# Softmax sums of four cross-attention layers: the exponentials folded on GpSimd, summed on VectorE in a later place

**Trace summary.** One profiled execution on the slowest core, in us unless ns is written; L12 is line 12 of the kernel. 1 busy time (PEld: TensorE's weight loads), 2 busy tenths in 40 slices (PEclk: granted clock), 3 DMA queues, 4 the chain that ended last, 5 costly groups with the idle time before them and its releaser, 6 DMA issues.

```text
span 1020.3 us, 16703 instructions
## 1 busy us (share of the span) xinstructions
PE 822.5 (81%) x5142; PEld 671.9 (66%) x5142; DVE 589.1 (58%) x1482; ACT 443.0 (43%) x1053; POOL 387.2 (38%) x385
## 2 busy tenths in 40 slices
PE   5989998899978968389758887499899983389991
PEld 2768885899966754246637676377667762388981
DVE  3078884355517964212369998633388987255444
ACT  3655554666635535123535443132456640143430
POOL 1324442111113464726434444510334430657741
PEclk9999997999999976789969998699979995599996
DMA  9520000000012000134400000000000010422314
GB/s 303 170 83 1 0 1 1 1 0 0 1 63 93 1 1 29 41 89 145 152 17 2 0 0 1 0 2 0 0 1 1 1 32 11 38 77 74 104 58 135
DMA packets 32279, 44.08 MB, mean 43 GB/s; under 512 B 3826, under 2 KB 24596, under 8 KB 31458
## 3 DMA queue, kind: packets, MB, share of 16 engines
q1 hardware_dynamic: 27618, 35.38, 10.9%
q0 software_dynamic: 4608, 8.02, 3.4%
HBM read 29.61 MB, written 15.25 MB: 44 GB/s over the span
## 4 chain that ended last, share of the span: by engine, by line
PE 52%; issue 16%; DVE 14%; POOL 7%; ACT 6%; DMA 2%; DVEq 0%; SPq 0%; POOLq 0%; ACTq 0%
PE PS L613 7%; PE PS L535 5%; PE PS L584 4%; PE PS L890 4%; PE PS L747 3%; PE PS L593 2%; POOL slots L1389 2%; POOL PR L1288 2%; PE PS L826 2%; PE PS L726 2%; PE PS L727 2%; PE PS L725 2%; PE PS L880 2%; PE PS L736 2%; PE PS L874 2%
## 5 line engine op out<-in xcount | busy, mean ns | idle before, releaser
L1288 POOL TENSOR_TENSOR PR<-PR,RI 128x616 f32<-128x616 f32 (+1 forms) x112 | 136.8, 1221 | 240.6 <-DVE RI L1544 240.6
L613 PE MATMUL PS<-VW,PT 128*128 128x128 f32 (+5 forms) x1120 | 155.2, 287 | 26.1 <-DVE ST L1500 15.6
L613 PEld LDWEIGHTS PS<-VW,PT 128*128 128x128 f32 (+2 forms) x1120 | 137.3, 195 | 48.1 <-issue 18.9
L1023 ACT ACTIVATE PT<-PS 128x512 f32<-128x512 f32 x112 | 66.8, 596 | 142.2 <-PE PS L598 142.1
L1516 DVE TENSOR_REDUCE MX<-PS 128x8 f32<-128x616 f32 (+1 forms) x112 | 89.0, 794 | 66.9 <-PE PS L584 57.8
L1877 DVE TENSOR_TENSOR HS<-PS,GS 128x384 f32<-128x384 f32 (+2 forms) x80 | 42.4, 530 | 106.1 <-ACT GS L1157 106.1
L584 PE MATMUL PS<-G,XTB 128*128 (+3 forms) x320 | 101.0, 441 | 3.3 <-DVE PR L1527 3.2
L1533 DVE TENSOR_REDUCE RS<-PR 128x8 f32<-128x616 f32 (+1 forms) x112 | 88.7, 792 | 10.1 <-ACT PR L1031 6.3
L1031 ACT ACTIVATE PR<-PR 128x616 f32<-128x616 f32 (+1 forms) x112 | 81.1, 724 | 27.6 <-DVE PR L1527 20.7
L584 PEld LDWEIGHTS PS<-G,XTB 128*128 128x128 f32 x320 | 55.6, 195 | 44.1 <-issue 41.7
L1779 DVE SCALAR_TENSOR_TENSOR HS<-PS,W,GS 128x128 f32<-128x128 f32 x144 | 41.6, 345 | 56.9 <-ACT GS L1096 56.9
(11 more groups left out here) (242 smaller groups left out, 1740.9 us busy)
## 6 DMA issues: line engine op xcount, KB each, us to landing
WS<-in_ew SPq DMA_DIRECT2D x8, 768.0 KB, 4.5
made<-XS SPq DMA_DIRECT2D x2, 2048.0 KB, 21.0
AW<-in_aw SPq DMA_DIRECT2D x2, 2048.0 KB, 7.6
RW<-made SPq DMA_DIRECT2D x16, 256.0 KB, 5.0
WS<-in_ew SPq DMA_DIRECT2D x8, 384.0 KB, 3.2
slots<-XS SPq DMA_DIRECT2D x1, 2064.0 KB, 14.2
XS<-slots SPq DMA_DIRECT2D x8, 258.0 KB, 3.0
AW<-in_aw SPq DMA_DIRECT2D x2, 1024.0 KB, 10.0
```

What stands on the lines that cost most here:

```text
L613: op = mm(acc, PT[0:m, c, :], VW[0:m, batch_of(t), hf * 5 + c, :], start=(hf == 0 and c == 0), stop=end)
L1023: A(PT[:, 0:4, :], PS[:, 4, :].rearrange("p (c n) -> p c n", n=P), ACT.Copy).then_inc(pte_ready, 1)
L1288: g.tensor_tensor(p, p, RI[:, q, :].unsqueeze(2).to_broadcast([P, 8, KEYS[l]]), ALU.mult).then_inc(prob_ready, 1)
```

**Old kernel.**

- median of three runs: 1028.46 us (1023.66 to 1028.71)
- the profiled execution: 1022.36 us, span 1020.3 us

**Reference program.**

```python
x = x + _L0_xattn_ref(_layernorm(x, axis=-1), ctx_768, ...)      # and so for L1, L2, L3
# inside, for each layer:
    attn = jax.nn.softmax(jnp.einsum('bqhc,bkhc->bhqk', q, k), axis=-1)
    out = jnp.einsum('bhqk,bkhc->bqhc', attn, v).reshape(B, Tq, h * C)
    return out @ Wo + bo
```

**Patch.** GpSimd gets a step `fold`: after the exponentials of a unit it adds the second half of each head's columns to the first half and writes 39 columns a head to a new buffer FD. With 78 keys that is one instruction; with 77 keys it adds 38 columns to 38 and copies the odd one. VectorE's sum reads these 39 columns and waits for the fold. GpSimd's order becomes fold of a unit, then normalisation of the unit before it. On VectorE the subtraction now follows the maximum directly, and the sum of the unit before comes after it.

```diff
--- before.py
+++ after.py
@@ -162,6 +162,7 @@
         MX = sb("MX", [P, 2, 8])
         RS = sb("RS", [P, 2, 8])
         RI = sb("RI", [P, 2, 8])
+        FD = sb("FD", [P, 2, 8 * KMAX // 2])
         OT = sb("OT", [P, 2, D])
         O6 = sb("O6", [P, 2, 6])
         O2 = sb("O2", [P, 2, 2])
@@ -219,6 +220,7 @@
         q_ready, qtb_ready = sem("q_ready"), sem("qtb_ready")
         score_ready, max_ready, sub_ready, exp_ready = sem("score_ready"), sem("max_ready"), sem("sub_ready"), sem("exp_ready")
         sum_ready, inv_ready, prob_ready = sem("sum_ready"), sem("inv_ready"), sem("prob_ready")
+        fold_ready = sem("fold_ready")
         pt_ready, pte_ready, out_ready, upd_done = sem("pt_ready"), sem("pte_ready"), sem("out_ready"), sem("upd_done")
         pte_last = sem("pte_last")
         o_chain, o_eps, o_rstd = sem("o_chain"), sem("o_eps"), sem("o_rstd")
@@ -260,6 +262,10 @@
         def keys_of(b):
 
             return G[:, 0:B * GROUP3].rearrange("p (b n) -> p b n", b=B)[:, b, :]
+
+        def fold_view(q):
+
+            return FD[:, q, :].rearrange("p (h k) -> p h k", h=8)
 
         def prview(l, i):
             return PR[:, i, 0:8 * KEYS[l]].rearrange("p (h k) -> p h k", k=KEYS[l])
@@ -1287,6 +1293,19 @@
                     p = prview(l, ph * H + hf)
                     g.tensor_tensor(p, p, RI[:, q, :].unsqueeze(2).to_broadcast([P, 8, KEYS[l]]), ALU.mult).then_inc(prob_ready, 1)
 
+                def fold(t, ph, hf):
+
+                    u = t * H + hf
+                    q = (ph * H + hf) % 2
+                    p, f = prview(l, ph * H + hf), fold_view(q)
+                    n = KEYS[l] // 2
+                    pool.wait_ge(exp_ready, u0 + u + 1)
+                    if l == 2:
+                        g.tensor_tensor(f, p[:, :, 0:n], p[:, :, n:2 * n], ALU.add).then_inc(fold_ready, 1)
+                        return
+                    g.tensor_tensor(f[:, :, 0:n], p[:, :, 0:n], p[:, :, n + 1:2 * n + 1], ALU.add)
+                    g.tensor_copy(f[:, :, n], p[:, :, n]).then_inc(fold_ready, 1)
+
                 def o_pow(t, par):
 
                     pool.wait_ge(o_eps, t + 1)
@@ -1296,8 +1315,13 @@
                     if l == 2 and not (isinstance(t, int) and t <= lag):
                         o_pow(t - lag - 1, (ph + 1) % 2)
                     for hf in range(H):
-                        normalise(t, ph, hf)
+                        fold(t, ph, hf)
+                        if hf:
+                            normalise(t, ph, hf - 1)
+                        elif not (isinstance(t, int) and t == 0):
+                            normalise(t - 1, before_by(l, ph, 1), H - 1)
                 in_groups(pool, l, body)
+                normalise(T - 1, GROUP[l] - 1, H - 1)
                 powers(2 * l + 1, 0)
                 if l == 2:
                     for t in range(T - lag - 1, T):
@@ -1529,8 +1553,8 @@
 
                 def total(t, ph, hf):
                     u, q = t * H + hf, (ph * H + hf) % 2
-                    dve.wait_ge(exp_ready, u0 + u + 1)
-                    v.tensor_reduce(RS[:, q, :], prview(l, ph * H + hf), AX.X, ALU.add).then_inc(sum_ready, 1)
+                    dve.wait_ge(fold_ready, u0 + u + 1)
+                    v.tensor_reduce(RS[:, q, :], fold_view(q), AX.X, ALU.add).then_inc(sum_ready, 1)
 
                 def invert(t, ph, hf):
                     u, q = t * H + hf, (ph * H + hf) % 2
@@ -1575,9 +1599,9 @@
                     for hf in range(H):
                         before_ = (t, ph, hf - 1) if hf else (t - 1, before_by(l, ph, 1), H - 1)
                         largest(t, ph, hf)
+                        shift(t, ph, hf)
                         if hf or not first:
                             total(*before_)
-                        shift(t, ph, hf)
                         if l == 2 and hf == H - 1 and updating:
                             end_update(done, before_by(l, ph, lag + 1) % 2)
                         if hf or not first:
```

**After the run.** Change in run time: +3.3%.

The changed kernel takes 1061.77 us (median; 1057.92 to 1063.42) where the kernel before took 1028.59 us in the same series: 3.3% slower, ratio 1.0328 with a 95% interval of 1.0283 to 1.0373. The profiled execution took 1063.2 us, its span is 1061.3 us, 41.0 us more than before. (The profiled execution of before lies at the fast end of its runs, so the two spans differ by more than the 33 us between the medians.

A forecast was written before the change was run, and what follows sets the result against it. TensorE was taken to hold the first and last attention layers, VectorE the third, and a new ring through GpSimd the second; +23 for the ring, -4 for the third layer and +1 for layer ends gave +20: 1048 us, range 1037 to 1060.

The forecast's parts named there:

- The ring in the second layer: Second layer, one unit a tile: fold before normalisation closes a 4.95 us pass against 3.32; twelve to thirteen passes add 23 us.
- In the other layers two units pass in one ring: Layers other than the second: 2.5 us for each unit, below the 2.85 that TensorE needs.
- The first and fourth layer are held by TensorE: First and last attention layers: TensorE busy 98 to 100%, so nothing taken from VectorE shortens them.
- The third layer, said to gain 4 us: Third layer, held by VectorE (18.55 of 20 us): gains only 0.2 to 0.3 us a tile, -4 us.
- two shorter sums: VectorE's sum over the folded columns: its time falls by about 0.39 us in each unit.
- The dependent starts: VectorE's subtraction and inversion: a step needing its predecessor begins 0.12 us after its end, an unrelated one overlaps by 0.09.
- The ends of the layers, 1 us: Ends of the layers: the change adds 1 us there.

**Why the prediction missed.**

The change made the kernel 3.3% slower for two reasons of similar size. In the second layer GpSimd's fold of a unit stands ahead of the normalisation of the unit before, which closed a chain of 5.1 us per tile where a tile had taken 3.16 (TensorE's transposes, ScalarE's copies and exponentials, the fold, the normalisation, and the next transposes): with the two swapped back in that layer alone the kernel took 1041.7 us, and the layer 62.7 us in place of 84.8, so 22.1 us of the 40.4 by which the four attention layers grew. And VectorE's new order costs 25.0 us over the four layers by itself: put alone into the kernel before, without any fold, it gave 1045.9 us, 2.1% more than before. These stage lengths come from one profiled execution of each kernel. By the medians, each over the kernel before in its own series, the swap takes the kernel from 3.3% slower to 1.8%, some 15 us, and the order costs 2.1%, some 22 us. The shorter sums give back what is left, 6.7 us net by the stage lengths, with the disturbance of VectorE by GpSimd's new work already in it. That is a difference of the other two: no run had the fold with VectorE's old order.

The forecast was 1048 us, range 1037 to 1060, slower with 0.88; the direction was right, the time lies 2 us above the range. Step by step:

- **The ring in the second layer, the closed chain just named, said to add 23 us (a pass of 4.95 us).** Right in its path and near in its size. The layer grew by 23.8 us (61.0 to 84.8), of which the swap of the two steps takes back 22.1; the settled pass is 5.09 us. The fold was sized too small (0.83 us for an estimate of 0.61), and the copy too (0.20 for 0.15). With an addition of only 8 columns in the fold's place the pass still took 4.34 us: the wait for the next unit's exponentials closes the chain, and the fold's work lengthens it. With the fold behind the normalisation the layer is still 1.7 us longer than before; VectorE's order alone made it 3.4 us longer.
- **In the other layers two units pass in one ring, so it does not bind.** The profile agrees: there a tile takes 5.87 us or more, the ring 5.1, and of the 27.0 us in which the transposes wait for normalised units 22.4 lie in the second layer. No run changed the ring in those layers.
- **The first and fourth layer are held by TensorE, so nothing taken from VectorE shortens them.** The forecast counted 0 for them; that the new order could lengthen VectorE's part there was left out. This step failed. They grew by 3.7 and 5.6 us. TensorE was busy 98 to 100%, but it and VectorE already stood in a closed chain with no room in it: the projection of a tile waits for VectorE's statistics of an older tile, and the maximum ahead of the next statistics waits for scores that stand behind that projection. In the kernel after:

```profile
103.72 1.38 PE L619 MATMUL PS<-VW,PT 128*128 x10
...
106.75 0.80 DVE L1540 TENSOR_REDUCE MX<-PS 128x8 f32<-128x616 f32 x1
...
109.12 0.29 DVE L1524 BATCH_NORM_STATS2 ST<-X  x1
...
109.60 0.93 PE L619 MATMUL PS<-VW,PT 128*128 x6
```

(The window ends within the last group.) From the projection to the maximum are 3.03 us, from there to the end of the statistics 2.66, to the next such projection 0.19: 5.88. Before, the three were 3.02, 2.47 and 0.21 (the statistics ended at 93.63 us, the projection started at 93.84), 5.70 in all. With the new order alone they were 3.02, 2.98 and 0.19, and such a tile took 6.19. So TensorE's part stayed, and VectorE's part, 0.19 us longer with the fold, went into the tile at once. In the fourth layer the same three parts are 2.92, 2.70 and 0.05 before and 2.97, 2.96 and 0.05 after. Over the steady tiles that is some 2 us in the first layer and some 3.5 in the fourth; the rest of the 9.3 us lies in the first tiles of each, where the granted clock was lower than before (0.92 for 1.00 over the first 20 us of the first layer, 0.67 for 0.73 in the fourth), and its cause stays open. A busy share of 100% was read as a reason why another engine's additions are free; it is one only as far as that engine has room.
- **The third layer, said to gain 4 us.** This step failed, and in its sign: it lost 7.3 us (117.1 to 124.4). From 0.78 us a tile for two shorter sums the forecast took off 0.5 to 0.6 for starts directly behind the step whose result is needed. Three terms were off. The new order alone cost 0.81 us a tile (6.91 to 7.72), 11.0 us over the layer. The dependent starts make 0.54 of it: from a maximum to the correction of the sum (which takes the masked keys out of it) 2.48 us for 2.15 before, and in the tile's other unit from the maximum to the residual update 2.35 for 2.14. The remaining 0.27 no run separates; in part VectorE then waited for TensorE's scores, 0.57 us before one maximum. The sum of 39 columns takes 0.47 us, not 0.39 to 0.40, so two of them save 0.64 us a tile and not 0.78. And the stretching of VectorE's two-input instructions by GpSimd, 7.6 us in this layer, was not in the sum at all. 11.0 - 10.2 + 7.6 is 8.4, near the 7.3 measured. With the two-input instructions replaced the kernel took 1053.2 us, and this layer 114.0 in place of 124.4. TensorE's granted clock is no rival here: it averaged 1.00 of full speed from 575 to 595 us and 0.92 from 595 to 615, and the tiles took 7.4 to 7.8 us in both.
- **The ends of the layers, 1 us.** Not separated by any run.

The missed steps were worth +9.3 us in the first and fourth layer where 0 was forecast, and +7.3 in the third where -4 was: some 20 us by the profiles, in which the kernel grew by 41.0 us. Between the medians it grew by 33, and the measured one lies 13.8 us above the forecast.

The Trainium skill, page "SBUF — State Buffer", section "Who interferes with whom", says that a VectorE instruction with two SBUF inputs contends with a GpSimd instruction that reads SBUF, that the pair of ports which the two share is an exclusive lock, and that the order of issue decides who blocks. The trace agrees: the correction that started 0.11 us after a fold ended 0.02 us after it, 0.76 us for 0.23, while the subtractions, which read one operand from PSUM and a broadcast from SBUF, kept 0.81 us, and the sums, with one SBUF input, 0.47. Before the change these instructions ran, but for one (0.63 us), when GpSimd was idle, so their rows showed no trace of it.

In the fourth layer the fold gave nothing back (a tile of 5.98 us with the new order alone, 5.96 with the fold), and the rows show where it went. With the fold:

```profile
838.05 0.80 DVE L1547 TENSOR_TENSOR PR<-PS,MX 128x616 f32<-128x616 f32 x1
838.06 0.83 POOL L1306 TENSOR_TENSOR FD<-PR 128x304 f32<-128x304 f32 x1 [0.82 <-ACT PR L1037]
839.07 0.48 DVE L1557 TENSOR_REDUCE RS<-FD 128x8 f32<-128x312 f32 x1 [0.21 <-POOL FD L1307]
```

and with the new order alone:

```profile
824.18 0.80 DVE L1523 TENSOR_TENSOR PR<-PS,MX 128x616 f32<-128x616 f32 x1
824.90 0.78 DVE L1533 TENSOR_REDUCE RS<-PR 128x8 f32<-128x616 f32 x1
```

The sum is 0.30 us shorter, but it starts 1.02 us after the subtraction and not 0.72, as it waits for a fold that itself waited for ScalarE's exponentials. From the maximum to the end of the statistics are 2.96 us with the fold and 2.98 with the order alone. No run moved the fold in this layer to test it.

**What to carry to other kernels.**

When a step is added to an in-order engine, write down what the step behind it now waits for, and follow that wait around through every engine back to itself; the time around, divided by the units that fit into it, bounds the pass, and it differs between layers with one unit and with two (5.1 us for one tile of one unit; by the same sum, not by a run, 2.55 for each of two). An engine that is busy 100% of the time can stand in such a chain with another: ask what it waits for, though it hardly ever idles. A step moved directly behind the one whose result it needs costs the overlap and the wait, 0.1 to 0.2 us each time here, and that must be set against what is saved. Work given to an engine because it is idle should be checked against what the other engine reads at that moment: VectorE's two-input instructions had been fitting into GpSimd's idle time.

**What the runs showed of the hardware.**

- A dependent VectorE step that waits for its predecessor's semaphore started 0.93 us after a maximum of 0.80 us in the first layer and 0.84 after one in the second, an independent one 0.71 us after it: 0.1 to 0.2 us per dependence, and 0.46 us more between a maximum and the statistics in the first layer, which holds two of them. The Trainium skill, page "VectorE: DVE Perf Modes", section "The DRAIN you can't avoid", reports a series of eight copies in which a semaphore after each cost nothing extra. These runs show another picture for steps that wait for their predecessor, 0.93 us from start to start where 0.71 is enough for one that doesn't, and the measurement decides.
- GpSimd's additions of two full inputs took 829 ns for 304 columns and 846 for 312, its multiplication by a broadcast 1218 ns for 616, and an addition of 8 columns 200 ns. Above the 8 columns that is 2.1 ns a column for the addition (629 ns over 296) and, if 8 columns of the multiplication take the same 200 ns (an assumption), 1.7 for it (1018 over 608): half the columns cost two thirds of the time, not half.
- A stretched VectorE instruction ended 0.02 us after GpSimd's where it had 8 columns, and 0.14 us after where it had 128, as if only its own last part was left to do once the other had ended.
